# A two-layer attention and MLP kernel: fewer, larger transfers between its tiles, one of them sent from another engine, and all orders made anew

## The chip, the cores and the metric

The kernel runs on one core of a Trainium2 chip. The metric is the device time of one execution in microseconds (us). The core has five engines that run side by side, each in the order of its own instructions, and wait for each other on semaphores: TensorE (PE in the rows; PEld is its loading of weights), VectorE (DVE), ScalarE (ACT), GpSimd (POOL) and SyncE (SP). SyncE computes nothing here; it issues transfers. Transfers of SyncE and of ScalarE go to two DMA queues, q1 and q10 in the profile.

## What is computed

Eight sequences of 512 tokens and 256 features go through two layers with residuals:

```python
x = x + L0_attn(layernorm(x))      # 16 heads of 16 features
x = x + L0_ffn(layernorm(x))       # weights and inputs rounded to a 4-bit grid in blocks of 16
x = x + L1_attn(layernorm(x))      # plain causal softmax attention with a distance bias, low-rank additions to the weights
x = x + L1_ffn(layernorm(x))       # 256 -> 1024 -> 256, integer weights with scales
```

The first attention is the involved one. A causal softmax limited to a token's own 64-token segment and the one before it gives one output; sums of the full softmax, weighted and decayed by segment, give per segment and head a 16x16 state `kv` of keys and values, and the queries times that state give a second output. The two are mixed by `tw` and `1 - tw`:

```python
out_t = softmax(scores where own or previous segment) @ v
w = decayed sums over segments of softmax(scores) * exp(index_decays), normed
kv = einsum('bhrs,bshd,bshe->brhde', w, k, v)
y = tw * out_t + (1 - tw) * einsum('brlhd,brhde->bhrle', q, kv)
```

## The kernel before

**Turns.** The work is a software pipeline over the eight sequences. Stage 0 (normalise and project for attention 0) works one sequence ahead, stage 1 (attention 0) and stage 2 (the 4-bit MLP) on the current one, stage 3 (attention 1) one behind, stage 4 (the integer MLP) two behind (`LAG`). A turn is one step of this; turns are numbered -1 to 9. Turns 2 to 6 hold all five stages and have the same orders on every engine. All engines meet at the end of a turn: each waits for `turn_done` of the others before it starts the next, and DVE's first instruction of a turn is the small memset of L1823.

**Orders.** `Steps` lists each turn's steps, with an engine, a duration, the steps needed first, the PSUM banks taken and freed, and `late`, the time from the end of a step until another engine can use its result. `Turn.plan` walks through them: on each engine the step that can start first is taken, ties go to the one with the longest way still to go (`urgency`) plus a number from the table `EARLIER` for its stream. The result is one fixed order per engine and turn, which `drive` then writes out. So a changed duration, `late` or table entry moves instructions on all engines. Each engine stands still while its next instruction waits, whatever stands behind it.

**Stacks.** Queries and keys are split into three bf16 parts, placed by SP in `ST` (L799, twelve transfers for half the heads, two `place` steps; for attention 1 also one at L797), from where PE computes scores (L901, L902). DVE takes maxima of the scores (L1620 for attention 0, L1671 for attention 1). Negated row maxima are split into three parts too, transposed by PE (L926, step `mx`), copied by ACT to `MXT` (L1324, step `mxc`), and sent by SP to three rows of `ST` (L823, step `rows`), so that the second score product (L979, L1006) already has them subtracted. ACT takes exponentials (L1303, L1317; those with row sums at L1285), POOL masks them, PE multiplies with the values (L992, L1021). The second product of a half of `ST` must have been made before the next placement over it: SP waits at L795 (attention 1's placement) for the last such product of attention 0.

**Closing a half** of the heads, four times in a full turn (two attentions, two halves). ACT copies the summed values of two groups to `QV` (L1364, `cp`) and after each sends the divisors in them to `ZC` (L1369, `zc`). After the second it waits for the first of these gathers and sends the odd rows of `QV` together with the even ones (L1372, "packing"). DVE inverts `ZC` (L1709, steps `C`), SP writes the inverses to DRAM (L815, `zo`), ACT spreads them over `QV` (L1378, `rd`) after it has waited for the inverses, for the second gather and for the packing; DVE multiplies (L1719, L1721, L1723), and after the second half PE projects (L1031).

**States.** DVE stages the 16x16 states of half the heads (L1735, `ks`), SP sends them to `KVB` in eight transfers (L809, `kb`), PE multiplies (L963, `lin`).

Other lines that the text names: L885 values and keys by token, their copies L1243 and L1246; L1141, L1154, L1161 and L1777, L1782, L1727 the 4-bit MLP on PE and DVE; L1172, L1179, L1804, L1812, L1418 the integer MLP; L1424 the store.

Of the kernel before, what the change touches and what calls it, by code (L numbers as in the profile page):

```python
# [30 lines left out]
D = 256  # L31
P = 128
NC = T // P
H = 16
DH = D // H
SEG = 64
NSEG = T // SEG
# [9 lines left out]
PARTS = 96  # L47
# [25 lines left out]
def pos_head(p):  # L73
    return (p // 8) * 8 + 4 * (p % 2) + (p % 8) // 2


def quad_positions(q):

    return [(q // 2) * 8 + (q % 2) + 2 * j for j in range(4)]
# [21 lines left out]

def values_of(VP, chunks, heads):

    return VP[:, chunks, heads, :].rearrange("p c j (s x) -> p (c j s) x", x=2 * DH + 1)[:, :, 0:2 * DH:2]


def banks_of(key):
# [34 lines left out]
class Steps:  # L142
# [62 lines left out]
    def begins(self, L):  # L205
# [6 lines left out]
        for hh in range(2):  # L212
# [7 lines left out]
            for x in range(2):  # L220
# [3 lines left out]
                self.add("SP", b, ("place", L, hh, x), 0.7, [("DVE", ("rb", L, hh, x)), ("PE", last)], late=5.5)  # L224
# [9 lines left out]
    def first_input(self):  # L234
        self.add("ACT", "x0", ("x0",), 0.4, [("PE", ("hT", 1))], late=4.0)
        self.layernorm("ln0", lambda n: [("ACT", ("x0",))] if n == 0 else [])
        self.begins(0)
# [1757 lines left out]
```

## Time and profile before

| what | value |
|---|---|
| median of three runs | 1929.15 us (1929.11 to 1936.12) |
| the profiled execution, its own time | 1926.67 us |
| its span, first to last instruction | 1924.3 us |
| PE, DVE, ACT, POOL busy | 84%, 71%, 46%, 17% of the span |
| mean granted clock of TensorE | 0.904 of full speed |
| the five full turns together | 1118.06 us, of which PE is busy 991.38 |

A row of instructions reads: line, engine, operation, tiles written and read, count, busy time, mean; "idle before" is the time for which that engine stood still just ahead of it, and behind the arrow stands who ended that. Busy times are unions, the ends of matmuls are modelled.

### The profile page before, as it was taken

The numbers are of one execution on the slowest core, as the hardware profiler recorded it, in microseconds if no ns is written. First come the engines' busy times: TensorE is split into PE (matmuls) and PEld (weight loads), VectorE is DVE, ScalarE is ACT, GpSimd is POOL, SyncE is SP. The second block draws the span as 40 slices with busy tenths as digits, with TensorE's granted clock in tenths as the row PEclk, the third lists the DMA queues.
The fourth block names the chain that finished last, engine by engine and source line by source line (L and its number), as shares of the span: only waits on it lengthen the run. The fifth ranks groups of instructions, "written<-read, shape, count | busy, mean of one in ns | idle before, by whom it ended". The sixth has DMA issues, their size and how long they took to land. (4 is left out here: it accounts for less than half of the span.)

```text
span 1924.3 us, 31075 instructions
## 1 busy us (share of the span) xinstructions
PE 1619.9 (84%) x10576; PEld 905.0 (47%) x10576; DVE 1368.5 (71%) x3936; ACT 879.8 (46%) x2123; POOL 335.9 (17%) x643
## 2 busy tenths in 40 slices
PE   3774777988889889897989888898898978797797
PEld 1343533444455545554455544555464544455454
DVE  6875786868747796687857777587966787677544
ACT  2651174625625274344736266252744447242341
POOL 2142013300222012210132002220122103131020
PEclk9787888998989989897999989899898978899898
DMA  9308006230333312350330603323131500500500
GB/s 197 55 18 117 1 15 89 41 55 24 44 57 46 53 28 40 49 80 17 51 55 19 75 23 44 60 50 46 29 52 37 82 12 19 74 16 15 67 30 11
DMA packets 104410, 90.96 MB, mean 47 GB/s; under 512 B 30591, under 2 KB 96559, under 8 KB 104239
## 3 DMA queue, kind: packets, MB, share of 16 engines
q1 hardware_dynamic: 82366, 63.29, 24.4%
q10 hardware_dynamic: 21888, 25.70, 4.8%
q8 instruction: 85, 1.39, 0.3%
q14 instruction: 71, 0.58, 0.1%
HBM read 26.16 MB, written 4.72 MB: 16 GB/s over the span
## 5 line engine op out<-in xcount | busy, mean ns | idle before, releaser
L901 PE MATMUL ps<-ST 111*128 111x256 bf16 (+7 forms) x1024 | 290.0, 338 | 92.2 <-ACT E L1285 36.9
L1285 ACT ACTIVATE E<-ps,NM 128x256 f32<-128x256 f32 (+3 forms) x512 | 258.5, 514 | 95.4 <-DVE NM L1627 50.7
L1671 DVE TENSOR_REDUCE TM<-ps 128x1 f32<-128x384 f32 (+3 forms) x384 | 213.0, 594 | 102.2 <-PE ps L902 99.7
L1620 DVE TENSOR_REDUCE BM<-ps 128x8 f32<-128x512 f32 (+2 forms) x384 | 227.8, 593 | 35.9 <-PE ps L902 34.1
L1886 POOL TENSOR_SCALAR_AFFINE_SELECT E<-E 128x512 f32<-128x512 f32 x128 | 88.0, 688 | 837.1 <-ACT E L1303 835.8
L901 PEld LDWEIGHTS ps<-ST 96*128 96x128 bf16 (+1 forms) x1024 | 107.0, 106 | 256.6 <-issue 81.9
L902 PE MATMUL ps<-M,idb 128*128 128x128 bf16 x1024 | 226.0, 243 | 0.0
L1317 ACT ACTIVATE E<-ps 128x1024 f32<-128x1024 f32 (+3 forms) x256 | 167.5, 705 | 92.3 <-PE ps L1021 53.0
L1896 POOL TENSOR_SCALAR_AFFINE_SELECT E<-E 128x256 f32<-128x256 f32 x256 | 121.5, 482 | 417.0 <-ACT E L1317 414.5
L1141 PE MATMUL ps<-WgT,hTB 128*128 128x352 f32 x512 | 163.0, 472 | 10.2 <-DVE mlp L1777 4.4
L1303 ACT ACTIVATE E<-ps 128x768 f32<-128x768 f32 (+1 forms) x128 | 96.9, 757 | 104.8 <-PE ps L992 55.7
L1172 PE MATMUL ps<-hTB,w 128*128 128x512 f32 x256 | 129.2, 634 | 16.1 <-ACT E L1285 14.5
L1141 PEld LDWEIGHTS ps<-WgT,hTB 128*128 128x128 f32 x512 | 98.0, 195 | 68.3 <-issue 10.1
L874 PE MATMUL ps<-hT,Wqkv 128*128 128x512 f32 x256 | 126.9, 621 | 2.8 <-ACT hT L1213 2.8
L916 PE MATMUL ps<-E,U 128*32 128x448 f32 (+3 forms) x1024 | 112.0, 514 | 19.7 <-DVE U L1641 19.3
L1179 PE MATMUL ps<-w,mlp 128*128 128x256 f32 x512 | 116.8, 383 | 4.3 <-DVE mlp L1804 4.3
L1879 POOL TENSOR_TENSOR WV<-VP,WT 128x384 f32<-128x384 f32 (+2 forms) x112 | 79.5, 722 | 216.6 <-PE ps L949 103.1
L902 PEld LDWEIGHTS ps<-M,idb 128*128 128x128 bf16 x1024 | 109.8, 107 | 12.8 <-issue 9.1
L1006 PE MATMUL ps<-ST 111*128 111x256 bf16 (+3 forms) x512 | 101.7, 303 | 9.3 <-ACT E L1317 7.5
L1161 PE MATMUL ps<-WdT,mlp 128*128 128x256 f32 (+1 forms) x384 | 102.4, 412 | 3.3 <-ACT mlp L1406 3.3
L1179 PEld LDWEIGHTS ps<-w,mlp 128*128 128x128 f32 x512 | 95.1, 190 | 20.0 <-issue 6.8
L1285 ACT ACTIVATION_READ_ACCUMULATOR E<-ps,NM 128x1 f32 x512 | 104.0, 203 | 0.0
(171 smaller groups left out, 2687.8 us busy)
## 6 DMA issues: line engine op xcount, KB each, us to landing
ST<-PT SPq DMA_DIRECT2D x384, 128.0 KB, 6.4
QV<-z_rows ACTq DMA_DIRECT2D x64, 128.0 KB
xn_keys<-in_x ACTq DMA_DIRECT2D x8, 512.0 KB, 3.9
xA<-in_x ACTq DMA_DIRECT2D x8, 512.0 KB, 3.9
QV<-QV ACTq DMA_DIRECT2D x32, 128.0 KB, 2.1
out<-xC ACTq DMA_DIRECT2D x8, 512.0 KB, 3.1
ST<-MXT SPq DMA_DIRECT2D x192, 4.0 KB
w<-in_fc_q SPq DMA_DIRECT2D x2, 1024.0 KB
```

Source lines behind the costliest of these rows:

```text
L874: mm = pe.matmul(slot(now, key), Wqkv[L][:, k, x * D + hh * P:x * D + (hh + 1) * P], hT[:, k, :], start=(k == 0), stop=(k == 1))
L901: pe.matmul(d, ST[0:K, 0, p, c * P:(c + 1) * P], ST[0:K, 1, p, 0:w], start=True, stop=False)
L902: mm = pe.matmul(d[:, c * P:w], idb[:, :], M1[:, :], start=False, stop=True)
L916: mm = pe.matmul(ps[32 * j:32 * j + 32, KW_BANK, 0:w], U[:, ring, j % 2, :], E[:, ring, j % 2, 0:w], start=(c == NC - 1), stop=(c == 0), s ...
L1141: mm = pe.matmul(slot3(now, key)[:, h, 0:FF0 // 2], hTB[:, k, c * P:(c + 1) * P], WgT[:, which, k, h * (FF0 // 2):(h + 1) * (FF0 // 2)], s ...
L1172: mm = pe.matmul(slot(now, key)[:, 0:T], w1[:, k, m * P:(m + 1) * P], hTB[:, k, :], start=(k == 0), stop=(k == 1))
L1179: mm = pe.matmul(slot(now, key)[:, 0:D], yT[:, m, c * P:(c + 1) * P], w2[:, m, :], start=(m == 0), stop=(m == 7))
L1285: ins = act.activation(E[:, i % 4, jj, 0:w], slot(now, key)[:, n * T // 2:n * T // 2 + w], ACT.Exp, bias=NM[:, i % 4, jj:jj + 1], accum_ou ...
L1317: act.activation(E1[:, i % 4, :, 0:w], slot3(now, key)[:, :, 0:w], ACT.Exp).then_inc(frees(now, key), 1)
L1620: return bm, counted(dve.tensor_reduce(bm, d.rearrange("p a (g n) -> p a g n", n=SEG), X, ALU.max))
L1671: dve.tensor_reduce(TM[:, c, positions], d, X, ALU.max, negate=True).then_inc(frees(now, key), 1)
L1896: pool.affine_select(tile, tile, [[0, 2], [1, P]], ALU.is_ge, 0.0, 0, -1).then_inc(masked[1].sem, 1)
```

## The change

1. **Heads are numbered plainly.** A group of four heads (`quad_positions`) takes positions 4q to 4q+3 where it took every second one. Views, the host's permutation of the weights, and the layout of `VP` follow; sizes and numbers of computing instructions stay.
2. **Max rows.** Step `rows` sends the 12 rows of a group in one transfer instead of three.
3. **States.** Step `kb` sends a half in four transfers of 32 partitions instead of eight of 16.
4. **Packing** is sent by SP, right behind the inverses, without a wait of its own. ACT's wait for the first gather goes. ACT's waits ahead of the spreading (`rd`) stay.
5. **Durations in the plan.** Sends are counted with the time that they take to issue, `late` is shortened in turn; some steps of DVE and POOL get longer durations.
6. **The table `EARLIER`** is replaced in whole.

```diff
-    return [(q // 2) * 8 + (q % 2) + 2 * j for j in range(4)]
+    return [4 * q + j for j in range(4)]
...
-    0: {'P0': 3, 'V0': 54, 'begin0': -37, 'close0': -81, 'dT': -40, 'down': 16, 'exp': -85, 'fci': -73, 'front0': -12, 'gT': -77,
+    0: {'P0': 227, 'V0': 184, 'begin0': -84, 'close0': 38, 'dT': 140, 'down': 16, 'exp': -4, 'fci': -32, 'front0': 155, 'gT': 56,
...
-                self.add("SP", b, ("place", L, hh, x), 0.7, [("DVE", ("rb", L, hh, x)), ("PE", last)], late=5.5)
+                self.add("SP", b, ("place", L, hh, x), 3.3, [("DVE", ("rb", L, hh, x)), ("PE", last)], late=2.6)
...
-            self.add("SP", parts, ("rows", L, q), 0.3, [("ACT", ("mxc", L, q))], late=2.8)
+            self.add("SP", parts, ("rows", L, q), 0.55, [("ACT", ("mxc", L, q))], late=2.3)
...
-            self.add("ACT", f"close{L}", ("zc", L, q), 0.35, [("ACT", ("cp", L, q))], late=3.0)
+            self.add("ACT", f"close{L}", ("zc", L, q), 0.8, [("ACT", ("cp", L, q))], late=2.8)
...
-            self.add("SP", f"close{L}", ("zo", L, h), 0.1, [("DVE", ("C", L, h, 1 - L))], late=2.4)
-            self.add("ACT", f"close{L}", ("rd", L, h), 0.1, [("SP", ("zo", L, h))], late=4.0)
+            self.add("SP", f"close{L}", ("zo", L, h), 1.15, [("DVE", ("C", L, h, 1 - L))], late=2.6)
+            self.add("ACT", f"close{L}", ("rd", L, h), 1.2, [("SP", ("zo", L, h))], late=3.0)
...
-                self.add("SP", "state", ("kb", h), 0.6, [("DVE", ("ks", h)), ("PE", ("lin", h - 1))], late=4.0)
+                self.add("SP", "state", ("kb", h), 2.3, [("DVE", ("ks", h)), ("PE", ("lin", h - 1))], late=2.6)
...
-                            for p in range(8):
-                                pair = slice(32 * (p // 2), 32 * (p // 2) + 32)
-                                sp.dma_start(KVB[p:P:8, :, pair], state_stage(half)[p * DH:(p + 1) * DH]).then_inc(state_in.sem, 16)
+                            for t in range(4):
+                                sp.dma_start(KVB[t:P:4, :, 32 * t:32 * t + 32], state_stage(half)[32 * t:32 * t + 32]).then_inc(state_in.sem, 16)
...
                             sp.dma_start(z_rows[L, half].rearrange("s j (k n) -> (s j k) n", n=SEG), ZC[:, :]).then_inc(inverse_out[L].sem, 16)
+                            sp.dma_start(QV[1:P:2, 0, :], QV[1:P:2, 1, :]).then_inc(packed[L].sem, 16)
...
-                            for part in range(3):
-                                sp.dma_start(ST[PARTS + part:PARTS + part + 1, 0, p0:p0 + 7:2, :],
-                                             MXT[32 * q + 4 * part:32 * q + 4 * (part + 1), :]).then_inc(max_rows_in[L][q].sem, 16)
+                            sp.dma_start(ST[PARTS:ALIBI_AT, 0, p0:p0 + 4, :], MXT[32 * q:32 * q + 12, :]).then_inc(max_rows_in[L][q].sem, 16)
...
                             if s == 1:
-                                act.wait_ge(*divisors_in[L][0].at(now, 16 * (half + 1)))
-                                act.dma_start(QV[1:P:2, 0, :], QV[1:P:2, 1, :]).then_inc(packed[L].sem, 16)
                                 yield ("rd", L, half)
```

**Where rows move.** On ACT, in a full turn, the second half of attention 0 closes. L1369 is the gather, L1372 the packing, L1324 the copy of attention 1's first max rows. Before:

```order
L1364 ACTIVATE QV<-ps 128x512 [waits attention_out_ready0,value_sums_done0]
L1369 DMA ZC<-QV 32x1x64 [waits inverses_out0,value_sums_copied0]
L1372 DMA QV<-QV 64x512 [waits divisors_gathered0_0]
L1324 ACTIVATE MXT<-ps 12x512 [waits psum_filled]
L1424 DMA out<-xC 128x4x256 [waits residual_done]
L1243 ACTIVATE VP<-ps 128x32x16 [waits psum_filled] x2
```

and now:

```order
L1422 DMA out<-xC 128x4x256 [waits residual_done]
L1324 ACTIVATE MXT<-ps 12x512 [waits psum_filled]
L1364 ACTIVATE QV<-ps 128x512 [waits attention_out_ready0,value_sums_done0]
L1369 DMA ZC<-QV 32x1x64 [waits inverses_out0,value_sums_copied0]
L1243 ACTIVATE VP<-ps 128x32x16 [waits psum_filled] x2
L1317 ACTIVATE E<-ps 128x1024 [waits key_weight_sums_done,psum_filled] x2
```

The copy of the max rows now stands ahead of the closing, and no instruction that waits for a gather stands between the gather and ACT's other work.

On SP, the end of a full turn: the placement for the next sequence (24 transfers), and the inverses of the last closing behind it. Before:

```order
L799 DMA ST<-PT 16x8x512 [waits psum_bank5_free]
L799 DMA ST<-PT 16x8x512 x5
L815 DMA z_rows<-ZC 64x64 [waits divisors_inverted1]
L823 DMA ST<-MXT 1x4x512 [waits psum_bank0_free,turn_done]
L823 DMA ST<-MXT 1x4x512 x2
```

and now:

```order
L801 DMA ST<-PT 16x8x512 [waits psum_bank4_free]
L801 DMA ST<-PT 16x8x512 x5
L816 DMA z_rows<-ZC 64x64 [waits divisors_inverted1]
L817 DMA QV<-QV 64x512
L824 DMA ST<-MXT 3x4x512 [waits psum_bank0_free,turn_done]
```

The packing stands on SP behind the placement and the inverses. It no longer goes out from ACT.

On PE, around the last second-product tiles of attention 0 (L979; the `x4` of 128x128 is the last) and the third token block of the integer MLP (L1179). Before:

```order
L979 MATMUL ps<-ST 128x192 x4
L979 MATMUL ps<-ST 128x128 x4
L992 MATMUL ps<-E,VP 32x192 x4
L901 MATMUL ps<-ST 128x384
L902 MATMUL ps<-M,idb 128x128
L916 MATMUL ps<-E,U 32x128 x4
L992 MATMUL ps<-E,VP 32x192 x4
L901 MATMUL ps<-ST 128x384
L902 MATMUL ps<-M,idb 128x128
L901 MATMUL ps<-ST 128x384
L902 MATMUL ps<-M,idb 128x128
L1179 MATMUL ps<-w,mlp 128x256 x8
```

and now:

```order
L1179 MATMUL ps<-w,mlp 128x256 x8
L979 MATMUL ps<-ST 128x192 x4
L979 MATMUL ps<-ST 128x128 x4
L901 MATMUL ps<-ST 128x384
L902 MATMUL ps<-M,idb 128x128
L992 MATMUL ps<-E,VP 32x192 x8
L901 MATMUL ps<-ST 128x384
L902 MATMUL ps<-M,idb 128x128
L916 MATMUL ps<-E,U 32x128 x4
```

That block of the MLP moved ahead of the last L979 tile, and so did the product with the first half's states (L963), which before stood between that tile and the scores of attention 1's second half.

## Rows read from the trace of the kernel before

**Rows 1.** Stretches, full turns 4, 5, 6, sum of turns 2 to 6: busy times, clock, DMA.

```profile
892.74:1115.07 222.33, 197.10 (x1317) 110.72 (x1318) 163.45 (x484) 108.78 (x265) 37.17 (x74) 0.92 0.30 46
1115.07:1339.57 224.50, 197.32 (x1317) 110.57 (x1318) 163.23 (x483) 109.01 (x265) 37.61 (x74) 0.92 0.29 45
1339.57:1561.66 222.09, 199.74 (x1317) 112.69 (x1318) 163.29 (x483) 108.95 (x265) 36.89 (x74) 0.91 0.29 46
sum 1118.06, PE 991.38 PEld 556.49 DVE 816.58 ACT 544.49 POOL 186.82; mean PE 198.28 PEld 111.30 DVE 163.32 ACT 108.90 POOL 37.37
```

**Rows 2.** Waits of PE, whole span: line, who ended them; total us, times, longest.

```profile
PE ps L901 <- ACT MXT L1324: 24.3, 7, 5.4
...
PE ps L1172 <- ACT E L1285: 14.5, 5, 4.0
...
PE ps L979 <- DVE mlp L1804: 9.8, 1, 9.8
```

**Rows 3.** Waits of ACT for a gather, whole span.

```profile
ACT MXT L1324 <- DMA ZC<-QV: 26.2, 5, 6.0
...
ACT E L1285 <- DMA ZC<-QV: 16.2, 4, 4.6
```

**Rows 4.** ACT in order of time, turn 4: start, us, instruction, idle before.

```profile
999.09 0.56 ACTq L1369 DMA_DIRECT2D ZC<-QV  x1
...
1003.71 0.59 ACT L1324 ACTIVATE MXT<-ps 12x512 bf16<-12x512 bf16 x1 [4.64 <-DMA ZC<-QV]
```

**Rows 5.** PE in order of time, turn 4.

```profile
984.35 0.73 PE L979 MATMUL ps<-ST 99*128 99x192 bf16 x8
...
992.38 1.72 PE L963 MATMUL ps<-qTs,KVB 128*128 128x64 f32 x14
...
994.97 3.67 PE L1179 MATMUL ps<-w,mlp 128*128 128x256 f32 x16
...
1004.35 0.34 PE L901 MATMUL ps<-ST 111*128 111x384 bf16 x1 [4.06 <-ACT MXT L1324]
...
1010.47 0.61 PE L901 MATMUL ps<-ST 111*128 111x512 bf16 x1
```

**Rows 6.** Waits of PE within turn 5 (1115.07:1339.57).

```profile
PE ps L901 <- ACT MXT L1324: 5.4, 1, 5.4
...
PE ps L1172 <- ACT E L1285: 4.0, 1, 4.0
```

**Rows 7.** Waits of PE within turn 6 (1339.57:1561.66).

```profile
PE ps L901 <- ACT MXT L1324: 4.2, 1, 4.2
```

**Rows 8.** Stretches behind PE's two waits in turn 5; the clock is third from last.

```profile
1175.00:1179.00 4.00, 4.00 (x10) 1.30 (x11) 1.79 (x7) 1.89 (x9) 0.00 (x0) 0.57 0.50 58
1230.00:1240.00 10.00, 9.33 (x83) 5.01 (x84) 4.74 (x12) 0.59 (x1) 3.23 (x5) 0.50 0.22 70
```

**Rows 9.** Issues on SP in order of time, turn 4.

```profile
982.65 5.22 SPq L809 DMA_DIRECT2D KVB<-YT  x8
...
988.81 9.11 SPq L799 DMA_DIRECT2D ST<-PT  x12
...
1057.12 20.90 SPq L799 DMA_DIRECT2D ST<-PT  x24
1078.06 0.60 SPq L815 DMA_DIRECT2D z_rows<-ZC  x1
```

**Rows 10.** Line L799, the placements: issue to landing.

```profile
DMA to landing us min/median/max: 3.3/6.4/16.5
```

**Rows 11.** Line L1372, the packing: issue to landing.

```profile
DMA to landing us min/median/max: 2.0/2.1/6.5
```

**Rows 12.** Line L815, the inverses, sent by SP: issue to landing.

```profile
DMA to landing us min/median/max: 1.7/1.8/8.8
```

**Rows 13.** ACT at the end of turn 4, behind its wait for the inverses and packing.

```profile
1087.95 0.40 ACT L1243 ACTIVATE VP<-ps 128x256 f32<-128x256 f32 x1 [8.95 <-issue]
```

**Rows 14.** Waits of DVE for the spread inverses, whole span.

```profile
DVE YT L1719 <- DMA QV<-z_rows: 43.0, 7, 17.2
```

More of the change, by code:

```diff
@@ L234, in first_input @@
     def first_input(self):
-        self.add("ACT", "x0", ("x0",), 0.4, [("PE", ("hT", 1))], late=4.0)
+        self.add("ACT", "x0", ("x0",), 0.6, [("PE", ("hT", 1))], late=4.0)
         self.layernorm("ln0", lambda n: [("ACT", ("x0",))] if n == 0 else [])
@@ L298, in attention @@
                      + ([("DVE", ("C", 0, 1, 3))] if L == 1 else [("PE", ("lo", 2))]))
-            self.add("ACT", f"close{L}", ("zc", L, q), 0.35, [("ACT", ("cp", L, q))], late=3.0)
+            self.add("ACT", f"close{L}", ("zc", L, q), 0.8, [("ACT", ("cp", L, q))], late=2.8)
             if q % 2 == 0:
                 continue
-            self.add("DVE", f"close{L}", ("C", L, h, 0), 0.45, [("ACT", ("zc", L, q))])
+            self.add("DVE", f"close{L}", ("C", L, h, 0), 0.56, [("ACT", ("zc", L, q))])
@@ L303, in attention @@
             if L == 0:
-                self.add("DVE", f"close{L}", ("C", L, h, 1), 0.15, [("DVE", ("C", L, h, 0))])
-            self.add("SP", f"close{L}", ("zo", L, h), 0.1, [("DVE", ("C", L, h, 1 - L))], late=2.4)
-            self.add("ACT", f"close{L}", ("rd", L, h), 0.1, [("SP", ("zo", L, h))], late=4.0)
-            self.add("DVE", f"close{L}", ("C", L, h, 2 - L), 0.6, [("ACT", ("rd", L, h))] + ([("PE", ("o", 0, NC - 1))] if L == 1 else []))
+                self.add("DVE", f"close{L}", ("C", L, h, 1), 0.24, [("DVE", ("C", L, h, 0))])
@@ L308, in attention @@
+            self.add("SP", f"close{L}", ("zo", L, h), 1.15, [("DVE", ("C", L, h, 1 - L))], late=2.6)
+            self.add("ACT", f"close{L}", ("rd", L, h), 1.2, [("SP", ("zo", L, h))], late=3.0)
+            self.add("DVE", f"close{L}", ("C", L, h, 2 - L), 0.75, [("ACT", ("rd", L, h))] + ([("PE", ("o", 0, NC - 1))] if L == 1 else []))
             if L == 0:
-                self.add("DVE", f"close{L}", ("C", L, h, 3), 0.6, [("DVE", ("C", L, h, 2)), ("ACT", ("linc", h))])
+                self.add("DVE", f"close{L}", ("C", L, h, 3), 0.7, [("DVE", ("C", L, h, 2)), ("ACT", ("linc", h))])
@@ L353, in mlp_int8 @@
             self.add("DVE", "fc", ("z", c, 1), 0.34, [("DVE", ("z", c, 0))])
-        self.add("ACT", "store", ("store",), 0.4, [("DVE", ("z", NC - 1, 1))], late=4.0)
+        self.add("ACT", "store", ("store",), 0.6, [("DVE", ("z", NC - 1, 1))], late=4.0)
 class Turn:
@@ L685, in build @@
         mp_ready = pair("max_parts_ready", 4)
-        max_rows_in = [[Signal(f"max_rows_in_stack{L}_{q}", 3 * 16, (1, 3)[L]) for q in range(4)] for L in (0, 1)]
+        max_rows_in = [[Signal(f"max_rows_in_stack{L}_{q}", 16, (1, 3)[L]) for q in range(4)] for L in (0, 1)]
         sums_copied = pair("value_sums_copied", 4)
@@ L958, in linear_out @@
                         key = ("lin", half)
-                        pe.wait_ge(*state_in.at(now, 8 * 16 * (half + 1)))
+                        pe.wait_ge(*state_in.at(now, 4 * 16 * (half + 1)))
                         start_group(key)
@@ L971, in probabilities0 @@
                         if c == 0:
-                            pe.wait_ge(*max_rows_in[0][q].at(now, 48))
+                            pe.wait_ge(*max_rows_in[0][q].at(now, 16))
                         start_group(key)
@@ L991, in values0 @@
                         for j in range(4):
-                            mm = pe.matmul(ps[32 * j:32 * j + 32, 6 + s, c * P:c * P + w], VP[:, c, 4 * half + j, 32 * s:32 * s + 32],
+                            mm = pe.matmul(ps[32 * j:32 * j + 32, 6 + s, c * P:c * P + w], carried(c, q, j),
                                            E0[:, i % E0_RING, j, 0:w], start=(c == 0), stop=(c == NC - 1), skip_group_check=True)
@@ L999, in probabilities1 @@
                         if i % 8 == 0:
-                            pe.wait_ge(*max_rows_in[1][q].at(now, 48))
+                            pe.wait_ge(*max_rows_in[1][q].at(now, 16))
                         start_group(key)
@@ L1020, in values1 @@
                         for j in range(4):
-                            mm = pe.matmul(ps[32 * j:32 * j + 32, 6 + s, c * P:c * P + w], VP[:, c, 4 * half + j, 32 * s:32 * s + 32],
+                            mm = pe.matmul(ps[32 * j:32 * j + 32, 6 + s, c * P:c * P + w], carried(c, q, j),
                                            E1[:, (2 * n + j // 2) % 4, j % 2, 0:w], start=(c == 0), stop=(c == NC - 1), skip_group_check=True)
@@ L1343, in weights @@
                             src = slot(now, key)[:, 0:T].rearrange("p (c j r) -> p c j r", c=NC, j=4)
-                            dst = WT[:, :, 8 * half + s:8 * half + s + 7:2, :]
+                            dst = WT[:, :, 4 * q:4 * q + 4, :]
                             act.activation(dst[:, 0:3, :, :], src[:, 0:3, :, 0:NSEG], ACT.Copy)
@@ L1944, in stack_rows @@
     for p in range(H):
-        slope = np.float32(start * start ** pos_head(p))
+        slope = np.float32(start * start ** p)
         s1 = bf16_round(np.array([slope]))[0]
@@ L1967 @@
     i = {k: np.asarray(v) for k, v in inputs.items()}
-    heads = np.array([pos_head(p) for p in range(H)])
+    heads = np.array([p for p in range(H)])
     feat = (heads[:, None] * DH + np.arange(DH)[None, :]).reshape(-1)
-    out_feat = (heads.reshape(2, 4, 1, 2) * DH + np.arange(DH).reshape(1, 1, DH, 1)).reshape(-1)
+    out_feat = (heads.reshape(2, 2, 4).transpose(0, 2, 1).reshape(2, 4, 1, 2) * DH + np.arange(DH).reshape(1, 1, DH, 1)).reshape(-1)
     turned = (heads.reshape(2, 1, 8) * DH + np.arange(DH).reshape(1, DH, 1)).reshape(-1)
```

36 lines of the change are left out of this document (19 added, 17 removed), and 34 rows, old and new, of the table EARLIER.

## Prediction

> **What bounds the kernel now.** I read the stretches by turn first. Five full turns take 1118.06 of the span's 1924.3 us; in a full turn PE is busy 198.3 us in the mean, DVE 163.3, ACT 108.9 [rows 1]. PE sets the pace, and what another engine does costs time only where it makes PE wait: 1118.06 - 991.38 = 126.7 us of the full turns, some 25 a turn. The chain of waits covers only a few per cent here and is of no use, so I took PE's waits by who ended them, then asked what held that engine. Two stand out: L901 waits for ACT's copy of the max rows, 24.3 us, and L1172 for ACT's exponentials, 14.5 [rows 2]; together 38.8. Behind both ACT itself had been standing: 26.2 us ahead of the copy, 16.2 ahead of the exponential, nine times, ended by the landing of a gather [rows 3]. Turn 4 shows how: the second gather goes out at 999.09, then comes the packing, which must wait for a gather of divisors; ACT gets to its copy at 1003.71 after 4.64 us of nothing [rows 4], and PE's scores, which want the bank that the copy frees, start at 1004.35 after 4.06 [rows 5]. So the wait belongs to the packing's place in ACT's queue.
>
> **Part by part.**
>
> *Packing leaves ACT.* The wait is gone from ACT in any order, since nothing between gather and `rd` waits for a gather now; in the full turns the copy also stands ahead of the closing. How much of 38.8 us comes back is read from two neighbouring turns with the same orders. Turn 5 has both waits, 4.0 and 5.4 us; turn 6 only the second, 4.2 [rows 6, 7]. That is 5.2 us less waiting, and turn 6 is 224.50 - 222.09 = 2.4 us shorter [rows 1]: a share of 0.46 arrives at the turn's end, the rest is taken back by later waits. (Turn 4, with 2.7 less well placed, is only 0.24 us longer than turn 6, so the share can be near 0.1; the sum of all five turns is nearer to turn 5's length, so I take 0.46.) 38.8 x 0.46 = 17.8 us. The clock adds to it. After the first wait TensorE's granted clock is 0.57 for some 4 us, after the second 0.50 for 10 [rows 8], the lower of its two levels, 1.2 GHz. The first costs 4 x 0.43 = 1.7 us of full-speed work and is in the share already; the second 10 x 0.50 = 5.0, so 3.3 more a turn, x 5 x 0.46 = 7.6. Term: **-25.4 us**. Bounds: nothing, if other waits take it all; all of 38.8 plus 5 x 6.7 of clock, 72 us, if none does.
>
> *Packing arrives on SP,* behind the inverses. It costs SP an issue of about 0.6 us, in a queue that mostly waits. But `rd` waits for it. Before it had landed long ahead of the inverses; now it is issued 0.6 us (the length of that issue) later and takes 2.1 where they take 1.8 [rows 9, 11, 12], so the spreading starts 0.9 us later. DVE waited for the spreading seven times, 43.0 us in all [rows 14]; 7 x 0.9 = 6 us on DVE, of which I let 4 reach PE, because at the ends of turns PE waits for DVE. Term: **+4**, between 0 and the case below.
>
> *Max rows and states in fewer sends.* Two issues less for each of 64 groups, four for each of 16 halves, at some 0.6 us: about 115 us less on SP. Work that waits for SP hides nearly all of it: neither transfer is among PE's larger waits. The last part is under way 1.2 and 2.4 us earlier than it was, which helps where a wait does end with it. Term: **-2**, from 0 to -8.
>
> *Heads renumbered.* The same instructions on other positions; single strides instead of double ones inside rows of the same length. Nothing in the trace prices this, and I take 0; a tenth of a per cent either way would be 2 us.
>
> *Orders.* The new table moves hundreds of instructions and has no single price. I looked for two things. First, one new danger. The scores of attention 1's second half need that half placed, and the placement cannot start before the last L979 tile. In turn 4 that tile ends at about 985.1 and those scores start at 1010.47 [rows 5], 25.4 us later, 21.3 without the wait of 4.06. In the new order one token block (3.67) and the product with the states (1.72) have gone from in between: 15.9 us are left. The placement needs 9.9 us of issuing (988.81 + 9.11, from the end of the states' issue at 987.87) and 6.4 until it lands, less the 0.6 of the last issue: 15.7 [rows 9, 10]. That is even; where a landing takes longer than the median PE waits. **+1 us a turn, +5.** Second, what the order can repair: turn 7 holds a wait of 9.8 us for the integer MLP's first layer [rows 2], and that layer now stands spread over the first half of that turn. **-5.** The other turns and waits may go either way; I leave 0 and put 15 us each way in the range.
>
> **Sum:** 1926.67 - 25.4 + 4 - 2 + 5 - 5 = 1903.3 for an execution like the profiled one. The median of the runs shown is 2.5 us above that one, so **1905.5 us**, 1.2% faster.
>
> **Rivals.**
>
> *A. The waits move.* The ACT wait goes, but placements and DVE's end of turn take its place: DVE is busy 163 of 224 us and in the last 20 us of a turn PE waits for it, and the margin of 0.2 us above is used up by slow landings (up to 16.5 us [rows 10]). At a share of 0.1 the first term is 5 us, the time 1926. For it: turn 4 against turn 6. Against: three of the five turns are as long as turn 5.
>
> *B. The packing holds ACT longer than the gather did: slower.* At a turn's end 24 placements leave SP, and the inverses right behind them [rows 9]. These landed after up to 8.8 us instead of 1.8 [rows 12], while the packing, sent from ACT at such moments, took up to 6.5 instead of 2.1 [rows 11]; ACT then stood 8.95 us at `rd` [rows 13]. Now the packing is behind the placements too. If at two closings of each of the nine turns that hold attention the packing lands 7 us late instead of beside the inverses, ACT stands 18 x 5 = 90 us longer; at a share of 0.46 that is +41, so 1905.5 + 41 - 4 = 1942. It decides from about +60 us of ACT's time at `rd`, some 3 us at each of 20 closings. Against: the inverses were behind the same placements already, so only what the packing adds counts.
> The Trainium skill (DMA: Bandwidth & Descriptors, "Queues, rings and completion order") says that SP and ACT own one ring each on the same 16 DMA engines, and that an engine takes turns between its rings. By that rule a packing on ACT's ring shared the engines with the placements, and on SP's it stands behind them; the 6.5 against 8.8 us agree with it.
>
> *C. Nearly all comes back.* With a more exact plan the new orders have few waits of the old size anywhere, and the clock falls less often. A share of 0.8 gives 38.8 x 0.8 + 5 x 6.7 x 0.8 = 58, so 1905.5 - 33 = 1873; half way is 1888.
>
> **How the numbers follow.** Forecast 0.42 (1893 to 1917), C 0.23, A 0.19, B 0.16. The predicted time is the forecast's, 1905.5. The range leaves out about a tenth at each end: from 1880, inside C, to 1934, inside B. About 0.5% (9.6 us, so under 1919.5 or over 1938.8) is what a measurement of this kernel can tell from no change. Faster: the forecast, C and a little of A, 0.67; same: most of A and the mild part of B, 0.21; slower: the rest of B, 0.12.
>
> **What would show it.** Right: in the new page no wait of ACT for the gathers, a full turn of 217 to 220 us, no wait of 4 us ahead of attention 1's scores and a clock at its upper level there. ACT's wait at `rd` grows by about 1 us. A shows as PE waits for placements (`ST<-PT`) or longer ones for DVE, with turns of 222 or more. B shows as waits of ACT ended by `QV<-QV`, and packings that land after 7 us or more. C shows as a turn of 212 us. The forecast is wrong if PE's busy time itself grows, which nothing above allows for.

## The result

| | before | after |
|---|---|---|
| median | 1930.51 us (4 runs, 1929.11 to 1936.12) | 1869.17 us (4 runs, 1862.53 to 1875.64) |
| profiled execution, its span | 1926.67, 1924.3 us | 1875.64, 1873.6 us |
| five full turns | 1118.06 us | 1083.79 us |
| mean granted clock over the span | 0.904 | 0.917 |

The ratio is 0.968 (0.964 to 0.972): 3.2% faster. The prediction said 1905.5 us with a range from 1880 to 1934. The sign was right, the size far off: 61 us came off where 25 were forecast, and the time lies 11 us below the range, just under rival C (1873).

The stretches by turn in the kernel after: full turns 2 to 6 and their sum, against [rows 1]. Columns are the length, busy time and instructions of PE, weight load, DVE, ACT and POOL, the granted clock, the DMA share and GB/s.

```profile
432.37:651.97 219.60, 193.90 (x1317) 110.22 (x1318) 166.66 (x483) 108.87 (x265) 38.59 (x74) 0.93 0.31 46
651.97:866.88 214.91, 194.17 (x1317) 109.92 (x1318) 166.31 (x485) 109.02 (x265) 38.60 (x74) 0.94 0.29 47
866.88:1082.51 215.63, 193.82 (x1317) 109.94 (x1318) 165.76 (x483) 109.04 (x265) 39.20 (x74) 0.94 0.30 47
1082.51:1300.34 217.83, 195.58 (x1317) 110.60 (x1318) 166.49 (x485) 109.04 (x265) 38.87 (x74) 0.92 0.30 47
1300.34:1516.16 215.82, 192.34 (x1317) 109.00 (x1318) 166.21 (x483) 109.19 (x265) 39.01 (x74) 0.94 0.30 47
sum 1083.79, PE 969.81 PEld 549.69 DVE 831.42 ACT 545.15 POOL 194.26; mean PE 193.96 PEld 109.94 DVE 166.28 ACT 109.03 POOL 38.85
```

Of the 50.7 us by which the span is shorter, the full turns give 1118.06 - 1083.79 = 34.3. Turn 0 gives 9.9 (192.4 to 182.5), turn 7 gives 5.7 (208.4 to 202.7), turn 1 gives 2.2, and the short stretches around them lose 1.4 again. Of the 34.3, PE's busy time gives 991.38 - 969.81 = 21.6 with the same number of matmuls, and the granted clock of the five turns rose from 0.91 to 0.93 in the mean; that part is a higher clock, and only 12.7 is less idle time.

Those 12.7 hide a swap. The waits of PE over the whole span, after:

```profile
PE ps L901 <- DMA ST<-PT: 40.6, 10, 8.4
PE ps L901 <- ACT E L1285: 35.5, 59, 2.1
PE ps L1154 <- DVE mlp L1775: 34.5, 6, 7.5
```

Both of [rows 2]'s ACT waits, 38.8 us, are gone: no wait for the copy of the max rows and none of L1172 of 4 us is left, and ACT waits for no gather at all. In their place L1154, which transposes the quantised products of the 4-bit MLP, waits for DVE once a full turn, for 7.5, 5.8, 7.0, 7.1 and 6.7 us (2.5 to 3.2 before), and the placements (`ST<-PT`) hold PE once in every full turn, for 3.0, 1.2, 1.5, 2.2 and 1.7 us. The other 31.0 of the 40.6 us stand in turns 0, 1, 7 and 8.

The wait at L1154 leads to something that I had not looked for. Towards the end of turn 4, the rows in order of time on SP, ACT, DVE and PE:

```profile
1023.55 17.50 SPq L801 DMA_DIRECT2D ST<-PT  x24
...
1038.86 0.56 ACTq L1369 DMA_DIRECT2D ZC<-QV  x1
...
1050.67 0.55 DVE L1707 RECIPROCAL ZC<-ZC 64x64 f32<-64x64 f32 x1 [7.76 <-DMA ZC<-QV]
...
1058.64 1.51 PE L1154 MATMUL ps<-idf,mlp 128*128 128x128 f32 x6 [6.96 <-DVE mlp L1775]
```

ACT issued the second half's last gather of divisors at 1038.86. SP was issuing 24 placements from 1023.55 to 1041.05, and those that it issued beside the gather needed over 10 us to land (last section). DVE, whose order has the reciprocal next, stood 7.76 us and went on at 1050.67, 11.8 us after the issue. Behind the reciprocal in its queue were the quantisation steps (L1464 to L1475, then L1775) for which L1154 waits. Turn 5 reads the same: gather at 1255.94, reciprocal at 1267.87. The same wait of DVE was 7.0 us over the whole span before, 8 times; now it is this:

```profile
DVE ZC L1707 <- DMA ZC<-QV: 50.0, 13, 8.3
```

### The profile page after: what moved, and what is told of

The parts are those of the page before. It is cut to its first block and busy times, and to the rows that moved or that the text cites. A ratio compares the mean times of both kernels' runs of the same rounds, so it can differ in the third digit from the quotient of the medians.

```text
span 1873.6 us, 30864 instructions
## 1 busy us (share of the span) xinstructions
PE 1594.4 (85%) x10576; PEld 898.1 (48%) x10576; DVE 1382.5 (74%) x3936; ACT 880.2 (47%) x2123; POOL 339.2 (18%) x643
## 5 line engine op out<-in xcount | busy, mean ns | idle before, releaser
L901 PE MATMUL ps<-ST 111*128 111x256 bf16 (+7 forms) x1024 | 282.9, 332 | 92.0 <-DMA ST<-PT 40.6
L902 PE MATMUL ps<-M,idb 128*128 128x128 bf16 x1024 | 219.8, 238 | 0.0
L1894 POOL TENSOR_SCALAR_AFFINE_SELECT E<-E 128x256 f32<-128x256 f32 x256 | 125.8, 499 | 397.1 <-ACT E L1317 394.6
L1141 PE MATMUL ps<-WgT,hTB 128*128 128x352 f32 x512 | 172.3, 493 | 10.9 <-ACT mlp L1404 9.3
L1141 PEld LDWEIGHTS ps<-WgT,hTB 128*128 128x128 f32 x512 | 103.8, 207 | 73.1 <-issue 17.4
L1172 PE MATMUL ps<-hTB,w 128*128 128x512 f32 x256 | 126.4, 623 | 4.1 <-ACT E L1303 2.3
L1179 PE MATMUL ps<-w,mlp 128*128 128x256 f32 x512 | 116.7, 383 | 2.3 <-DVE mlp L1802 2.1
L902 PEld LDWEIGHTS ps<-M,idb 128*128 128x128 bf16 x1024 | 109.0, 106 | 11.8 <-issue 7.3
L1006 PE MATMUL ps<-ST 111*128 111x256 bf16 (+3 forms) x512 | 101.6, 303 | 8.4 <-ACT E L1317 5.6
L1403 ACT ACTIVATE mlp<-ps 128x640 f32<-128x640 f32 x32 | 22.5, 704 | 177.3 <-PE ps L1154 164.0
L1179 PEld LDWEIGHTS ps<-w,mlp 128*128 128x128 f32 x512 | 95.2, 190 | 19.4 <-DVE mlp L1802 3.1
```

The lines of the kernel that those rows point to most:

```text
L901: pe.matmul(d, ST[0:K, 0, p, c * P:(c + 1) * P], ST[0:K, 1, p, 0:w], start=True, stop=False)
L902: mm = pe.matmul(d[:, c * P:w], idb[:, :], M1[:, :], start=False, stop=True)
L1141: mm = pe.matmul(slot3(now, key)[:, h, 0:FF0 // 2], hTB[:, k, c * P:(c + 1) * P], WgT[:, which, k, h * (FF0 // 2):(h + 1) * (FF0 // 2)], s ...
L1172: mm = pe.matmul(slot(now, key)[:, 0:T], w1[:, k, m * P:(m + 1) * P], hTB[:, k, :], start=(k == 0), stop=(k == 1))
L1179: mm = pe.matmul(slot(now, key)[:, 0:D], yT[:, m, c * P:(c + 1) * P], w2[:, m, :], start=(m == 0), stop=(m == 7))
L1894: pool.affine_select(tile, tile, [[0, 2], [1, P]], ALU.is_ge, 0.0, 0, -1).then_inc(masked[1].sem, 1)
```

## The experiments

Twelve more kernels ran. Times are medians of four executions, with the ratio to the kernel before as it ran in the same rounds (medians from 1927.4 to 1933.1 us); so a difference of 3 us between two rows of different rounds tells nothing. Full turns are those of the profiled execution, read as above. An edit shifts the lines below it: L979 of the kernel after is L980 or L981 in some of these, and L986 in e11.

| kernel | us | ratio (95%) | five full turns |
|---|---|---|---|
| before | 1930.51 | | 1118.1 |
| after | 1869.17 | 0.968 (0.964 to 0.972) | 1083.8 |
| e1 all transfers, old orders | 1879.58 | 0.974 (0.970 to 0.978) | 1069.8 |
| e2 new orders alone | 1902.15 | 0.986 (0.982 to 0.990) | 1103.9 |
| e3 after, packing on ACT | 1871.36 | 0.970 (0.966 to 0.974) | 1080.4 |
| e4 packing on SP alone | 1893.34 | 0.981 (0.976 to 0.987) | 1083.6 |
| e8 after, old orders in full turns | 1860.85 | 0.964 (0.959 to 0.970) | 1072.2 |
| e9 e1, the late wait back | 1900.98 | 0.985 (0.979 to 0.991) | 1093.7 |
| e13 e1, the early wait back | 1883.25 | 0.977 (0.974 to 0.979) | 1077.4 |
| e10 e1, three row sends | 1878.37 | 0.974 (0.968 to 0.980) | 1066.5 |
| e12 e1, eight state sends | 1891.69 | 0.983 (0.979 to 0.987) | 1076.3 |
| e14 after, three row sends | 1899.50 | 0.985 (0.982 to 0.987) | 1101.8 |
| e11 after, gather waited for later | 1839.43 | 0.954 (0.947 to 0.961) | 1049.7 |
| e17 e8, gather waited for later | 1843.55 | 0.956 (0.953 to 0.958) | 1051.7 |

### Transfers against orders

**e1**: the kernel after, with the durations and the table of orders of before.

```diff
-    2: {'P0': 99, 'P1': 117, 'V0': -119, 'V1': -55, 'begin0': -92, ...
+    2: {'P0': -15, 'P1': 24, 'V0': -33, 'V1': -29, 'begin0': -63, ...
...
-                self.add("SP", b, ("place", L, hh, x), 3.3, [("DVE", ("rb", L, hh, x)), ("PE", last)], late=2.6)
+                self.add("SP", b, ("place", L, hh, x), 0.7, [("DVE", ("rb", L, hh, x)), ("PE", last)], late=5.5)
```

> All changes of the transfers and of the head numbers, but the durations and the table of the plan as before, so every order is the one before. Theory W (ACT's wait for the gather was the cost, and its end is the gain): PE's two waits of 4 to 5 us a turn go, and most of the gain is there: 1885 to 1900 us. Theory O (the new orders carry the gain, the transfers little): 1910 to 1925 us. The difference to the changed kernel (1869) is what the new durations and table give.

**e2**: the reverse, the kernel before with the new durations and table.

> The kernel before with the new durations and the new table, and nothing else: three sends of max rows, eight of states, packing on ACT behind its wait for the gather. Theory W: ACT still stands for the gather in each closing, so over half of the gain is missing: 1895 us or more. Theory O: 1880 us or less.

**e3**: the kernel after with the packing back on ACT, behind its wait.

```diff
-                            sp.dma_start(QV[1:P:2, 0, :], QV[1:P:2, 1, :]).then_inc(packed[L].sem, 16)
...
                             if s == 1:
+                                act.wait_ge(*divisors_in[L][0].at(now, 16 * (half + 1)))
+                                act.dma_start(QV[1:P:2, 0, :], QV[1:P:2, 1, :]).then_inc(packed[L].sem, 16)
                                 yield ("rd", L, half)
```

> The changed kernel with the packing sent by ACT again, behind its wait for the first gather. Theory W: ACT stands some 3.5 us more in each of 32 closings, 112 us, of which about half reaches the end where it blocks PE: 1895 to 1920 us. Theory O: within 10 us of 1869. The price of the packing on SP (one more transfer behind the placements) falls away, so a time under 1869 would say that SP was the worse place.

**e4**: the kernel before with only that move made, the other way round.

> The kernel before with the packing on SP behind the inverses and nothing else; all orders as before. Theory W: equal to the run with all old orders within 5 us, 1890 to 1905 us, since rows and states cost little. Theory O: 1915 us or more.

Measured: e1 1879.58, e2 1902.15, e3 1871.36, e4 1893.34 us. So packing alone is worth 1930.5 - 1893.3 = 37 us under the old orders (its ratio of 0.976 to 0.987 leaves some 10 us either way; its executions lie between 1882.6 and 1904.4) and, with everything else in place, 1871.36 - 1869.17 = 2 under the new ones, which is nothing. Theory W had at least 26 us for that. e4 was also expected within 5 us of e1 and is 14 above it, which the part on rows and states takes up. Under the new orders ACT still waits for a gather, but less often and at work that PE does not need at once. In e3 ACT's waits for a gather were these, at other work than in [rows 3]:

```profile
ACT VP L1242 <- DMA ZC<-QV: 11.8, 3, 4.6
...
ACT mlp L1396 <- DMA ZC<-QV: 6.5, 1, 6.5
```

New orders and moved packing cure the same wait, and their gains do not add: 37 us for the packing alone, 28 for the orders alone, and 2 for the packing once everything else is there. e1 also shows that the new orders are no gain where most of the time is. Its full turns take 1069.75 us, 14 less than those of the kernel after; what the new orders win, they win in turns 0, 1 and 7 (191.4, 206.9, 207.7 us in e1; 182.5, 203.8, 202.7 after).

**e8**: the kernel after, with the old durations and table for the five full turns and the new ones elsewhere.

```diff
-        self.plan(Steps(stages, number))
+        self.plan((StepsBefore if len(stages) == len(LAG) else Steps)(stages, number))
```

> All changed transfers; durations and table of before for the five full turns, the new ones for the other turns. In the runs so far the full turns take 1069.8 us by the old orders and 1083.8 by the new, while turns 0, 1, 7 and 8 are together some 17 us shorter by the new. If turns do not depend on their neighbours' orders, the profiled span is 1083.8 - 1069.8 = 14 us below the changed kernel's, at about 1860 us, and below both. If the gain of the new orders came from the whole, it stays at 1869 or above.

Measured 1860.85 us, full turns 1072.2 and turn 0 181.3: the two halves of the new table separate, and the better one of each can be had together.

### What each of the two waits cost

e4 showed that my first term was too small. It was worked out with one share for both of [rows 2]'s waits, so I put each back by itself into e1.

**e9**: the packing on ACT, with its wait, only at attention 0's second half (the wait ahead of attention 1's scores); SP leaves it out there.

```diff
+                                if (L, half) == (0, 1):
+                                    act.wait_ge(*divisors_in[L][0].at(now, 16 * (half + 1)))
+                                    act.dma_start(QV[1:P:2, 0, :], QV[1:P:2, 1, :]).then_inc(packed[L].sem, 16)
                                 yield ("rd", L, half)
```

> All changed transfers with all orders of before (1879.6 us), but in one of the four closings of a turn, the second half of attention 0, the packing goes out from ACT again behind its wait for the first gather. That brings back PE's wait ahead of attention 1's scores, 4 to 5 us in each of five full turns. By the share of 0.46 with the clock of the prediction: +18 us, 1898. If all of the wait reaches the end and the lower clock behind it is paid in full: 23 + 5 x 5 = +48, up to 1927; without the clock +23, 1903.

**e13**: the same with `(L, half) == (0, 0)`, the early wait.

> As the run with one wait back, but for the first half of attention 0: the wait ahead of L1172, 2.7 to 4.0 us of PE in four of the five full turns before, 14 us in all. The second half's wait cost 21 us of the median. If waits cost more than their length because the clock falls behind them: 14 to 20 us, 1894 to 1900. By the prediction's share of 0.46: +6, 1886.

e9 lost 21.4 us, e13 3.7. The 18 us expected of e9 by the share of 0.46 come near by luck: they were for waits of 4 to 5 us, and the waits that came back were of some 2. That e13 would lose 14 to 20 us through the clock was wrong. The waits that came back, of e9:

```profile
ACT MXT L1325 <- DMA ZC<-QV: 13.5, 5, 3.7
...
PE ps L902 <- ACT MXT L1325: 11.8, 7, 3.1
```

and of e13, nearly those of [rows 2 and 3] at L1172:

```profile
PE ps L1173 <- ACT E L1286: 16.2, 5, 4.0
```

e13's full turns are 7.7 us longer than e1's for 16.2 us of waiting; e9's are 23.9 longer for under 12. The place of a wait counts more than its length. Where time is lost or regained is seen from the time in a turn at which PE starts certain tiles, the mean of turns 3 to 6, worked out from the traces (lines by their numbers in the kernel before, tiles counted from 0 within the turn; the last row is the start of the last of its transposes' groups of six):

```
us from the turn's start                  before    e1    e13    e9    e4    e12
first attention, L979 tile 32               74.0   73.2   74.9  73.2  73.1  73.4
attention 1, L926 tile 16                  106.7  105.9  107.7 105.9 105.8 106.1
attention 1, L901 tile 96                  119.3  112.0  113.8 115.3 112.0 112.3
attention 1, first L1006 tile              125.9  116.6  118.4 121.1 116.5 116.8
first output projection tile               137.2  128.0  129.8 132.5 130.6 130.3
last token block's L1154                   217.4  207.3  208.9 212.3 209.8 209.7
```

In the kernel before, the early wait (2.9 us in the mean) has left 0.8 us by time 74; in e13 1.6 to 1.8 of 3.2 remain to the end. The late wait is 4.7 us in the mean in the kernel before, yet it puts PE 125.9 - 116.6 - 0.8 = 8.5 us behind, and nothing of that is ever regained. In e9 a late wait of some 2 us costs 4.5 to 5. (The kernel before differs from e1 in rows and states too; against e4, which differs from it in the packing alone, the late wait gives the same 8.5 us.)

Right behind the late wait the clock is down. Ten microseconds behind e9's wait in turns 3, 4 and 5, and ten from the same tiles on in e1's turn 3:

```profile
772.00:782.00 10.00, 9.97 (x91) 5.99 (x92) 5.56 (x15) 0.65 (x1) 3.25 (x5) 0.66 0.26 76
987.40:997.40 10.00, 10.00 (x99) 6.23 (x100) 5.31 (x14) 1.00 (x2) 3.21 (x5) 0.83 0.28 78
1206.50:1216.50 10.00, 10.00 (x85) 5.69 (x86) 5.31 (x14) 0.00 (x0) 3.25 (x5) 0.51 0.24 73
```

```profile
769.00:779.00 10.00, 9.87 (x105) 6.14 (x104) 6.50 (x18) 2.03 (x4) 3.14 (x5) 1.00 0.25 69
```

PE is busy nearly throughout in all, at 0.66 and at 1.00; 10 x 0.34 = 3.4 us of full-speed work is the missing part in turn 3. The other turns read the same: behind the late wait the clock is 0.50 to 0.55 in all five turns of the kernel before and 0.51 to 0.83 in e9, where e1 has 1.00 in all five. Turns 4 and 5 of e9 have nearly the same wait, 2.03 and 2.13 us, but clocks of 0.83 and 0.51 behind it, and these turns are 3.0 and 7.3 us longer than e1's.

Behind the early wait it is otherwise. Ten microseconds behind it in e13's turn 3, and from the same tile on in e1's:

```profile
720.80:730.80 10.00, 10.00 (x44) 3.89 (x44) 7.49 (x26) 7.57 (x23) 0.00 (x0) 0.83 0.28 34
```

```profile
715.60:725.60 10.00, 7.20 (x31) 3.02 (x32) 6.54 (x24) 6.01 (x18) 0.00 (x0) 0.90 0.57 62
```

Without the wait PE stands there for 2.8 of the next 10 us anyway, at 0.90; with it PE works through, at 0.83. So the early wait mostly replaces other waits, while behind the late one there is nothing to replace (e1's PE is busy 9.87 of 10 us) and a clock of 1.00 to lose. Over the five turns e9's PE is busy 986.35 us and e1's 969.11, which is 17.2 of the 23.9 us between them. The clock cannot be held at will on the chip, so its share in the price is read from these rows and not from a run that changes it alone.

### Rows and states

**e10**: e1 with the max rows in three sends a group, on the new positions.

```diff
-                            sp.dma_start(ST[PARTS:ALIBI_AT, 0, p0:p0 + 4, :], MXT[32 * q:32 * q + 12, :]).then_inc(max_rows_in[L][q].sem, 16)
+                            for part in range(3):
+                                sp.dma_start(ST[PARTS + part:PARTS + part + 1, 0, p0:p0 + 4, :],
+                                             MXT[32 * q + 4 * part:32 * q + 4 * (part + 1), :]).then_inc(max_rows_in[L][q].sem, 16)
```

> As with all orders of before, but the max rows of a group sent in three transfers again. States still in four. If the max rows are what separates the packing alone (1893) from all transfers changed (1880): 1890 to 1895. If states or the head numbers are: 1880, no change. The prediction gave both together 2 us.

**e12**: e1 with the states in eight sends a half instead of four.

```diff
-                                sp.dma_start(KVB[t:P:4, :, 32 * t:32 * t + 32], state_stage(half)[32 * t:32 * t + 32]).then_inc(state_in.sem, 16)
+                                for u in range(2):
+                                    sp.dma_start(KVB[t + 64 * u:64 * u + 64:4, :, 32 * t:32 * t + 32],
+                                                 state_stage(half)[32 * t + 16 * u:32 * t + 16 * u + 16]).then_inc(state_in.sem, 16)
```

> All transfers changed, all orders of before, but the states of a half sent in eight transfers of 16 partitions again. The packing alone ran at 1893, all transfers changed at 1880, and three sends of max rows at 1878, so 13 us belong to the states or to the head numbers. States: 1890 or more. Head numbers (or chance between runs): 1880.

**e14**: e10's edit in the kernel after, so with the new orders.

> The changed kernel, new orders, with the max rows of a group in three sends again. By the old orders that cost nothing. The new orders count on the shorter send, and with none of the transfers changed they ran at 1902 against 1871 with max rows, states and heads changed: PE then waited 22 us for max rows, against 7. Theory (an order that is made with the shorter time leaves no slack): 1880 to 1890. Else 1869.

By the old orders fewer row sends are worth nothing (1878.37 against 1879.58 us) and fewer state sends 12 us. By the new orders the row sends are worth 1899.50 - 1869.17 = 30 us, more than the 11 to 21 expected. Neither is the issue time as such.

The states' price runs over three queues. In e12's turn 4 SP is still issuing states when the inverses are ready, and ACT must not spread them before the packing has landed. SP and ACT of e12, turn 4:

```profile
988.34 6.20 SPq L811 DMA_DIRECT2D KVB<-YT  x8
994.58 0.60 SPq L818 DMA_DIRECT2D z_rows<-ZC  x1
995.22 0.60 SPq L819 DMA_DIRECT2D QV<-QV  x1
...
997.37 1.13 ACTq L1378 DMA_DIRECT2D QV<-z_rows  x2
998.60 1.30 ACT L1319 ACTIVATE E<-ps 128x768 f32<-128x768 f32 x2 [3.15 <-issue]
...
999.47 0.61 PE L1008 MATMUL ps<-ST 111*128 111x256 bf16 x2 [2.35 <-ACT E L1319]
```

and, of ACT's ten waits that e12's packing ended, the five at L1319, one in each full turn:

```profile
  ACT E L1319: 12.4, 5
```

In e1 the same states take four issues, 2.68 us together, and ACT spreads without a pause:

```profile
985.55 2.68 SPq L810 DMA_DIRECT2D KVB<-YT  x4
988.28 0.61 SPq L816 DMA_DIRECT2D z_rows<-ZC  x1
...
990.03 1.94 ACT L1317 ACTIVATE E<-ps 128x1024 f32<-128x1024 f32 x2
991.73 0.56 ACTq L1376 DMA_DIRECT2D QV<-z_rows  x1
```

This is rival B's path, ACT held at `rd` behind the packing, with the states ahead of it and not the placements. e4 has it too: in the table above e4 and e12 take 14.1 and 13.5 us from the L1006 tile to the output projection, where the kernel before, e1, e13 and e9 take 11.3 or 11.4. So the states cost 2.1 to 2.7 us a turn once the packing stands behind them on SP; in the kernel before it did not.

With the new orders the max rows are what is late. e14's waits of PE for them,

```profile
PE ps L1008 <- DMA ST<-MXT: 10.6, 5, 2.2
PE ps L981 <- DMA ST<-MXT: 10.6, 7, 2.2
```

answer to these in the kernel after (first 1.7, then 4.9 us):

```profile
PE ps L979 <- DMA ST<-MXT: 4.9, 5, 1.3
PE ps L1006 <- DMA ST<-MXT: 1.7, 2, 0.9
```

That is 14.6 us of waiting for 18 us in the full turns. (The profiled executions of the two are only 17.3 us apart: e14's is its fastest, the kernel after's its slowest.) e2, the new orders with all the old sends, shows the same pair (11.8 and 10.3 us) and so loses a part of what its orders gain.

### The gather that DVE waits for

**e11**: the kernel after; in full turns DVE takes attention 1's reciprocal and its follow-up later, behind the gating steps of the next tiles, and ACT's spreading follows behind its fourth `tanh`.

```diff
         self.length = max(done.values())
+        if len(self.stages) == len(LAG):
+            for engine, stream, name, behind in (("DVE", "close1", ("C", 1, 1, 1), ("q2", 2, 9)),
+                                                 ("DVE", "close1", ("C", 1, 1, 0), ("q2", 1, 9)),
+                                                 ("ACT", "close1", ("rd", 1, 1), ("tanh", 3))):
+                order = self.order[engine]
+                order.remove((stream, name))
+                order.insert([n for s, n in order].index(behind) + 1, (stream, name))
```

> The changed kernel; in full turns DVE's step that inverts the last closing's divisors moves behind the second quantisation of the 4-bit MLP, its multiplication behind the third, and ACT's spreading behind its next tanh. In the changed kernel DVE stands 7.8 us for that gather at the end of turn 4 and PE then 7.0 us for DVE. If the place of that wait is the cost: 5 us less a turn, 1869 - 25 = 1845. If the end of the turn is held by DVE's own work or by the last closing in any order: 1869 or a little more.

**e17**: e8 with the same move of the second and third step.

> The mixed orders (1860.9), and in full turns DVE's last multiplication of the last closing behind the third quantisation, ACT's spreading behind its next tanh. There DVE stood 4.5 us for the spread inverses and PE then 2.7 and 2.8 us for DVE. If waits at the end of a turn cost as in the run with the late gather: 5 x 5 = 25 us less, 1836, about the best run's 1839 or below it. If the old orders' end is held by DVE's work: 1855 or more.

Measured 1839.43 and 1843.55 us: 30 and 17 us less than the kernels that they come from, where some 25 were expected of each. DVE's wait for the gather in e11:

```profile
DVE ZC L1714 <- DMA ZC<-QV: 17.9, 13, 2.6
```

It was 50.0 us with a longest of 8.3. The wait of L1154 for DVE (L1161 in e11) is down from 34.1 to 2.2 us in the full turns; placements still hold PE, 10.3 us in five turns, at the scores of attention 1's second half. The full turns are the shortest of all:

```profile
sum 1049.66, PE 956.75 PEld 539.55 DVE 831.63 ACT 544.80 POOL 192.87; mean PE 191.35 PEld 107.91 DVE 166.33 ACT 108.96 POOL 38.57
```

34.1 us less than in the kernel after, 13.1 of them in PE's busy time. DVE's busy time is the same (831.42 and 831.63), so it was never too much work for DVE, only work in an order that stood behind a transfer. How the 30 us divide among the three moved steps was not tried. e11 is the best kernel here, 4.6% faster than before and 1.6% faster than the change.

## Why the prediction was partly right and wrong in size

- **What bounds the kernel.** Right: PE, held by two waits that belong to the packing's place in ACT's queue. e4 moves it alone and takes 37 us; e9 and e13 put the waits back one at a time and 21.4 and 3.7 us return, though in e9 at less than half its old length.
- **Packing leaves ACT, -25.4. Here the prediction failed.** The mechanism was right, the term mis-sized. The step was the share of 0.46, read from turn 5 against turn 6. Those two differ mostly in the early wait, which is largely regained, and I applied that share to the late wait too and to the clock behind it. The late wait is not regained at all and costs about twice its length: the clock behind it is 0.50 to 0.55, and that is paid in full. With 0.8 us a turn for the early wait and 8.5 for the late one the same sum is 5 x 9.3 = 46 us; packing alone measured 37, and the states that it uncovered (12 us by e12) account for the difference. My upper bound, 72 us, held; the value taken from between the ends did not.
- **Packing on SP, +4.** Not seen as a loss. After the change packings landed after 2.1 us in the median, as in [rows 11], and up to 11.1 us instead of 6.5; in the full turns all but one were there within 3 us. At the turn's end that is DVE's wait again: the inverses and the packing behind it go out (1051.24 in turn 4) only when the placements, issued until 1041.05, are nearly done. Two of ACT's pauses ended with it, of 13.3 and 3.6 us. The wait of DVE in [rows 14] fell from 43.0 us to 16.4, in e1 it stayed at 43.1, so the orders did that.
- **Rows and states, -2.** Mis-sized: I asked whether these transfers were among PE's waits before. That says nothing of the kernel after. States gave 12 us by the old orders, because the packing, in its new place, stands behind them. Rows gave nothing by the old orders and 30 by the new ones, which are planned with the shorter send.
- **Heads, 0.** Bounded only. e4 (old positions, three row sends, eight state sends) is at 1893.3 us and e12 (new positions, one row send, eight state sends) at 1891.7, with the row sends worth nothing there: within 2 us, though e4's own runs scatter from 1882.6 to 1904.4.
- **Orders, placement danger +5.** Right in mechanism; 9.6 us in five turns instead of 5, since 15.9 us against 15.7 left no room. (From 987.87 to the end of the issues is 10.05 us and not 9.9, so the margin was under 0.1.) Landings went from 6.4 to 8.1 us in the median.
- **Orders, turn 7's wait -5.** Right in size: turn 7 is 5.7 us shorter. The wait of 9.8 us is gone, but a placement wait of 6.7 stands there instead, so part of the 5.7 comes from elsewhere.
- **Orders, the rest 0, with 15 us each way.** The two halves are large and of opposite sign: full turns 14 us worse than by the old orders (e1), turns 0, 1 and 7 together 17 better. I had not looked for what the orders put behind the gather in DVE's queue, the one item that cost most (30 us by e11).
- **Rival B** did not come about through placements: the packing landed after up to 11.1 us, where it had 6.5 on ACT's queue, but the two pauses of 13.3 and 3.6 us are far from the 60 at which B was to decide. Its path is real, as e4 and e12 showed at 2.1 to 2.7 us a turn. The 6.5 and 8.8 us that were read there as rings taking turns are of a packing at 851 us and of inverses at 313 us, so they are no test of it.
- **Rival A** was half right: placements and DVE did take the place of the ACT waits, 9.6 and 34 us in the full turns (DVE held L1154 for 14.5 before). But that came with the orders and not from the wait that was removed: e1's full turns have no wait for placements, and 2.3 to 3.2 us at L1154 as before.
- **Rival C** has the right time, 1873, for partly the right reason. Its sign, turns of 212 us, is nearly met by e1 (mean 214.0), not by the kernel after (216.8).
- **The sum.** 1903.3 and 2.5 are 1905.8, not 1905.5; nothing hangs on it.
- **Signs.** No wait of ACT for gathers and the upper clock ahead of attention 1: both met. A full turn of 217 to 220 us: two of five are, three are shorter.

The 61 us in the order packing, other transfers, orders: packing 37, the rest of the transfers 14 (e4 to e1), and 10 for the orders (e1 to after). In another order the parts have other sizes, as e2 and e3 show. Between the profiled executions of the last two, the turns that are not full give 20.0 us and the full ones take 14.0 back.

**Open.** The clock's part in the price of a late wait is read from rows of several turns, as said, and not from a run that changes it alone. Whether the placements could start earlier in e11 was not tried, nor the renumbered heads by themselves.

## What to carry to other kernels

A wait has no price of its own: put it back alone, at its place, and measure. Two waits of 3 and 5 us in the same turn cost 0.8 to 1.7 and 8.5 us here, and a share found at one must not be used for the other. Look at what follows in a run without the wait: an engine that would stand soon anyway regains it, one that is busy throughout does not, and on PE the clock behind it is lost too. Edits that cure the same wait do not add, and a transfer that nobody waits for can get a price when another is put behind it. When an order is made anew, look at what stands behind every wait for a transfer in an in-order queue, also where the engine is far from full: moving three steps gave half as much as the whole change.

## What the runs showed of the hardware that I had not expected

A small gather issued by ACT needed 11.8 us until DVE could use it while 24 placements issued by SP were moving. Its issue took 0.56 us. By queue (packets, MB, the packets' times added up as a share of 16 engines, which can pass 100%), this is what moved in the kernel after from 1039.30 to 1047.80 us:

```profile
q1 hardware_dynamic: 1197, 1.09, 114.4%
```

and from 1047.80 to 1049.40 us:

```profile
q1 hardware_dynamic: 153, 0.13, 76.0%
q10 hardware_dynamic: 36, 0.01, 7.0%
```

The gather's 36 packets on q10 did not begin until 9 us after its issue and were then done in under 2 us. The two placements that SP issued at 1038.2 and 1038.9, beside it, took this long to land:

```profile
DMA to landing us min/median/max: 10.2/10.4/10.6
```

So the gather came no sooner than they did: the other queue gave it no way past the placements. The Trainium skill (DMA: Bandwidth & Descriptors, "Queues, rings and completion order") has one ring each for SP and ACT on the same 16 engines and lets an engine go from ring to ring after each packet. By that alone a gather of 36 packets would have had its turns among the placements' packets soon after its issue; this trace shows none for 9 us, and the measurement decides. Where the gather stood in that time is not shown.

A send of 12 rows holds SP's queue for 0.70 to 0.84 us, 0.76 in the median; the three that it replaces took 0.57 each in the median. So one larger send is 1 us shorter than three in issue time, but by the old orders that bought nothing, and by the new ones 3.6 us a full turn.
